# Transposing normalised rows by DMA instead of on TensorE in an attention and feed-forward kernel

## The edit

Tiles 0 to 3 stay as they were. For tiles 4 to 15 SyncE issues one DMA per tile that transposes both parts (128 x 1024 float16, 256 KB) from `x2_parts` straight into `x2T`; the eight TensorE transposes and ScalarE's copy of these tiles are gone. ScalarE's write of the next tile's high part now waits for the DMA of the tile before it, since there is still one `x2_parts`, and a block's gate and up wait for its four DMAs. SyncE issues the stores of the results from the same queue, in a fixed order.

```diff
+            def turn_x2(t):
+                sp.wait_ge(x2l_ready, t + 1)
+                sp.dma_start_transpose(row(x2T, t % (2 * TPB)).rearrange("p (a r) -> p a r", r=P),
+                                       x2_parts[:, :, :].rearrange("p a n -> p (a n)")).then_inc(x2_turned, 16)
+
+            def store(t):
                 sp.wait_ge(out_ready, t + 1)
                 sp.dma_start(batch(out, t), row(X1, t)).then_inc(out_done, 16)
+
+            turn_x2(TPB)
+            turn_x2(TPB + 1)
+            for u in range(TPB):
+                store(u)
+                if u < TPB - 2:
+                    turn_x2(TPB + u + 2)
+            for b in range(1, BLOCKS):
+                if b < BLOCKS - 1:
+                    for u in range(TPB):
+                        turn_x2((b + 1) * TPB + u)
+                for u in range(TPB):
+                    store(b * TPB + u)
...
             def x2_high(t, rows, parts, buffers=1):
                 act.wait_ge(x2_ready, t + 1)
-                wait(act, xt_done, t + 1 - buffers)
+                if isinstance(t, int) and t < TPB:
+                    wait(act, xt_done, t + 1 - buffers)
+                elif not isinstance(t, int) or t > TPB:
+                    act.wait_ge(x2_turned, t * 16 - 16 * TPB)
                 nc.scalar.activation(parts[:, 0, :], rows[:, :], ACT.Copy).then_inc(x2h_ready, 1)
...
-                        if cc == 3 and not first and not last:
-                            xt_out((b + 1) * TPB + j, at_next * TPB + j)
...
                         x2_high(TPB + u, normed[0], x2_parts)
-                        xt_out(TPB + u, at_next * TPB + u)
...
-                    pe.wait_ge(xt_ready, b * TPB + TPB)
+                    if first:
+                        pe.wait_ge(xt_ready, TPB)
+                    else:
+                        pe.wait_ge(x2_turned, b * (16 * TPB))
...
-                        if cc == PER_J - 1 and not first and not last_block:
-                            transpose_x2((b + 1) * TPB + j, x2_parts)
...
-                        if first and u == 1 and c == HC // 2 - 3:
-                            transpose_x2(TPB, x2_parts)
-                        if first and u == TPB - 1 and c == HC // 2 - 1:
-                            transpose_x2(2 * TPB - 1, x2_parts)
...
-                    if first and u in (1, 2):
-                        transpose_x2(TPB + u, x2_parts)
```

More of the change, by code:

```diff
@@ L143, in xattn_ffn @@
         s_stats2, var2_ready, rstd2_ready, x2_ready = sem("s_stats2"), sem("var2_ready"), sem("rstd2_ready"), sem("x2_ready")
+        x2_turned = sem("x2_turned")
         x2h_ready, x2l_ready, xt_done, xt_ready = sem("x2h_ready"), sem("x2l_ready"), sem("xt_done"), sem("xt_ready")
@@ L186, in _ @@
                     load(i * 2 + p, p)
-            with sp.Fori(0, TILES) as t:
+            def turn_x2(t):
[3 more added lines that the diff above has]
+            def store(t):
                 sp.wait_ge(out_ready, t + 1)
                 sp.dma_start(batch(out, t), row(X1, t)).then_inc(out_done, 16)
+            turn_x2(TPB)
[10 more added lines that the diff above has]
+                    store(b * TPB + u)
             sp.wait_ge(out_done, 16 * TILES)
@@ L366, in _, with ffn_block @@
             wt_out(LAST - 1)
-            def ffn_block(b, at_next):
+            def ffn_block(b):
                 first = isinstance(b, int) and b == 0
@@ L420, in _ @@
             nc.scalar.activation(silu_table[:, :], ones[:, :], ACT.Silu)
-            ffn_block(0, 1)
+            ffn_block(0)
             with act.Fori(1, BLOCKS - 1) as b:
-                ffn_block(b, b - 1)
-            ffn_block(BLOCKS - 1, 0)
+                ffn_block(b)
+            ffn_block(BLOCKS - 1)
         @block.vector
@@ L767, in ffn_block @@
                 first = isinstance(b, int) and b == 0
-                last_block = isinstance(b, int) and b == BLOCKS - 1
                 with pe.Fori(0, NJ) as j:
-                    pe.wait_ge(xt_ready, b * TPB + TPB)
+                    if first:
+                        pe.wait_ge(xt_ready, TPB)
+                    else:
+                        pe.wait_ge(x2_turned, b * (16 * TPB))
                     for cc in range(PER_J):
```

## The program it belongs to

```python
x = x + xattn(layernorm(x), ctx, ctx)     # x, ctx: 16 x 128 x 512, float32
    # per batch: sigmoid(Q^T K / sqrt(128)), then V times it; Q = layernorm(x), K = V = ctx
x = x + ffn(layernorm(x), w_gate_up, w_proj)   # H = 2048
    wq = ternary_quant(w)                 # groups of 64: sign pattern times the mean magnitude, bf16
    gate, up = split(x @ wq_gate_up.T)    # 512 -> 2 x 2048
    h = rms_norm(silu(gate) * up)
    ffn = h @ wq_proj.T                   # 2048 -> 512
```

## The kernel as it stood

| what | us |
|---|---|
| time, median of 3 runs (lowest, highest) | 507.44 (507.21, 508.93) |
| the profiled execution's own time | 507.25 |
| its span in the profile | 505.5 |
| TensorE matmul busy (share of the span) | 486.9 (96%) |
| VectorE busy | 313.9 (62%) |
| ScalarE busy | 219.9 (44%) |
| GpSimd busy | 194.2 (38%) |
| chain that ended last: TensorE's share | 81% |
| the same: gate and up L782, projection L803 | 33%, 23% |

### Its profile

One profiled execution on the slowest core, in us unless ns is written; L12 is line 12 of the kernel. 1 busy time (PEld: TensorE's weight loads), 2 busy tenths in 40 slices (PEclk: granted clock), 3 DMA queues, 4 the chain that ended last, 5 costly groups with the idle time before them and its releaser, 6 DMA issues.

```text
span 505.5 us, 7620 instructions
## 1 busy us (share of the span) xinstructions
PE 486.9 (96%) x2218; PEld 273.3 (54%) x2218; DVE 313.9 (62%) x521; ACT 219.9 (44%) x300; POOL 194.2 (38%) x166
## 2 busy tenths in 40 slices
PE   8999999999997888799999999999999999999997
PEld 4444445455443333488544458844446884444785
DVE  4999888898789899741577761067775104545211
ACT  3777767777865764622244440034443003333100
POOL 2222212243165666552356561045565103454300
PEclk9999999999998998999999999999999999999999
DMA  7444444432121221001000000100000000000011
GB/s 183 108 86 114 112 84 114 90 73 38 24 41 21 30 33 21 0 22 41 22 0 0 0 0 22 41 21 0 0 0 0 24 38 23 0 0 0 0 43 41
DMA packets 12432, 19.08 MB, mean 38 GB/s; under 512 B 1152, under 2 KB 5248, under 8 KB 12416
## 3 DMA queue, kind: packets, MB, share of 16 engines
q0 software_dynamic: 5504, 6.29, 8.4%
q1 hardware_dynamic: 6912, 12.59, 7.5%
HBM read 20.97 MB, written 4.19 MB: 50 GB/s over the span
## 4 chain that ended last, share of the span: by engine, by line
PE 81%; issue 7%; DVE 7%; ACT 3%; DMA 1%; POOL 1%; DVEq 0%; ACTq 0%; POOLq 0%
PE pair L782 33%; PE acc L803 23%; PE pair L702 10%; PE acc L718 10%; DVE w_q L480 3%; ACT half_b L315 1%; PE acc L693 1%; PE w_bank L710 1%; PE x_bank L728 1%; DVE w_q L485 1%; DVE h L633 1%; PE acc L745 1%; ACT silu L395 1%; DMA w_in<-w_proj 1%; PE w_bank L816 1%
## 5 line engine op out<-in xcount | busy, mean ns | idle before, releaser
L782 PE MATMUL pair<-x2T,WT 128*128 128x512 f16 (+1 forms) x1024 | 226.9, 382 | 0.0
L782 PEld LDWEIGHTS pair<-x2T,WT 128*128 x1024 | 100.2, 99 | 119.5 <-issue 4.7
L273 POOL TENSOR_TENSOR sq_acc<-sq_acc,silu 128x512 f32<-128x512 f32 x64 | 99.2, 1549 | 127.9 <-ACT silu L395 127.9
L803 PE MATMUL acc<-WpT,h_hi 128*128 128x512 f32 x256 | 101.1, 395 | 0.0
L803 PE MATMUL acc<-WpT,h_lo 128*128 128x512 f32 x256 | 99.8, 390 | 0.0
L633 DVE TENSOR_TENSOR h<-silu,pair 128x512 f32<-128x512 f32 x64 | 43.9, 686 | 52.5 <-PE pair L782 46.8
L395 ACT ACTIVATE silu<-h 128x512 f32<-128x512 f32 x64 | 40.3, 629 | 82.9 <-DVE h L633 82.9
L380 ACT ACTIVATE silu<-pair 128x512 f32<-128x512 f32 x64 | 37.9, 591 | 77.0 <-PE pair L782 77.0
L718 PE MATMUL acc<-scores,VT 128*128 128x512 f32 x128 | 58.4, 599 | 0.4 <-DVE X L454 0.4
L702 PE MATMUL pair<-C,normed 128*128 128x512 f32 x128 | 57.7, 593 | 0.0
L676 DVE SCALAR_TENSOR_TENSOR X<-acc,inv_rms,X 128x512 f32<-128x512 f32 (+1 forms) x16 | 12.0, 751 | 71.7 <-PE acc L803 66.7
(11 more groups left out here) (60 smaller groups left out, 419.5 us busy)
## 6 DMA issues: line engine op xcount, KB each, us to landing
X<-x SPq DMA_DIRECT2D x16, 256.0 KB, 2.9
C<-ctx SPq DMA_DIRECT2D x16, 256.0 KB, 2.7
w_in<-w_gate_up POOLq DMA_DIRECT2D x16, 256.0 KB, 3.9
out<-X SPq DMA_DIRECT2D x16, 256.0 KB, 2.0
w_in<-w_proj POOLq DMA_DIRECT2D x8, 256.0 KB, 4.0
```

What stands on the lines that cost most here:

```text
L273: nc.gpsimd.tensor_tensor(sq_acc[:, :], sq_acc[:, :], silu[cc % 2][:, :], ALU.add).then_inc(acc_ready, 1)
L782: last = nc.tensor.matmul(pair[p][:, side, :], w[:, k * P:(k + 1) * P], rows, start=(k == 0 and part == 0), stop=(k == KD - 1 and part == 1))
L803: last = nc.tensor.matmul(acc[u % 2][:, :], rows[:, c, u * P:(u + 1) * P], WpT[:, c, :], start=(c == 0 and part == 0), stop=(c == HC - 1 a ...
```

## Forecast, written ahead of the run

TensorE was taken to bound the kernel from block 0's projection to block 2's end; 8.3 us of idle time minus 5.4 us of transposes gave +2.9 us, so 510.3 us, between 501.5 and 525.

## Measured

Change in run time: -1.0%.

| | us |
|---|---|
| before, median of 4 runs (lowest, highest) | 507.63 (507.21, 508.93) |
| after, median of 4 runs (lowest, highest) | 502.14 (501.06, 503.38) |
| ratio, 95% interval | 0.9897 (0.9874 to 0.9919) |
| span in the profile, before and after | 505.5, 499.7 |

The kernel became faster by 5.5 us, 1.1%; the runs of one kernel scatter by about 2 us, and the interval of the ratio allows 4.1 to 6.4 us. The time is the one that the prediction gave to its other side (502.0), not the one it forecast (510.3).

What follows compares the result with a forecast made beforehand.

Steps and rivals of the forecast that it cites:

- its other side: The transposing DMA lands as fast as a plain one, within 3.9 us, nothing waits: 502.0 us; chance of faster 0.36.
- what is removed: Eight TensorE transposes per tile hold up the next matmuls by 0.45 us; twelve tiles moved give 5.4 us less.
- ScalarE does not count: ScalarE's copies go too, but ScalarE is not the limit from block 0's projection to block 2's end.
- the landing time of the transposing DMA: Landing time L of each DMA through `x2_parts`, estimated at 6 us, about twice the slower plain copy.
- stand idle for 8.3 us before block 1: With L at 6 us tile 7 lands at 249.0, against block 1's start at 240.7: TensorE idles 8.3 us.
- when the last tile of block 1, tile 7, lands: In block 0's projection: 219.36 + 3 x 1.88 + 4 L = 225.0 + 4 L us.
- The bound taken from the plain copies: Plain copies of the same 256 KB land in 2.0 to 2.9 us, the lower bound for L.
- The break-even of 3.9 us: For tiles 4 to 7, before block 1's start at 240.7, L up to 3.9 us costs nothing.
- the rule of four: For tiles 4 to 7, beyond L of 3.9 us every further microsecond of L costs four.
- some 11 us of landing are hidden for tiles 8 to 15: A tile is due only every 14.4 us there, so L is hidden up to some 11 us.
- what a stop costs afterwards: At block 1's start the prediction counted only TensorE's idle time, 8.3 us, and nothing after it.

## Afterwards

### Why the prediction was wrong

**The main cause.** The kernel became 5.5 us faster because TensorE no longer makes twelve tiles' transposes, and because the DMA that replaces them lands in 3.0 us, early enough that TensorE never waits for it. With only the transposes put back on TensorE, read by nobody, the changed kernel took 507.25 us, which is the time before (507.3 beside it); with only ScalarE's copies put back it took 502.25 us and kept the gain.

**Right: what is removed.** The prediction read 0.45 us per tile from the gap between the start of a tile's transposes and that of the next matmul, twelve times, 5.4 us. Measured were 5.5 us, with 4.1 to 6.4 in the interval. By place the two traces give 0.46 us per tile in the gate and up of blocks 1 and 2, and 0.56 in the projection of block 0, where the transposes stand among float32 matmuls: 5.9 us in all. So this term was a little small, and that the prediction's 502.0 us for a kernel in which nothing waits lies so close to the 502.14 measured is partly chance.

**Right: ScalarE does not count.** The prediction called the removal of ScalarE's twelve copies worth nothing, and with 12.1 us of them put back the time rose by 0.1 us, less than the runs scatter.

**Wrong: the landing time of the transposing DMA.** This step turned the sign. No row of the kernel before had such a DMA; its plain copies of 256 KB landed in 2.0 to 2.9 us. The prediction doubled the slower one to 6 us, with no row that called for a doubling, and from that had TensorE stand idle for 8.3 us before block 1. The DMA landed in 3.0 us (3.0 to 3.1 over twelve), and TensorE did not wait. The prediction had also worked out when the last tile of block 1, tile 7, lands: at 225.0 us plus four landings, one for each of the tiles 4 to 7. With 3.0 us that is 237.0, ahead of block 1's start, which it put at 240.7; measured were a landing at about 237.9 and a start at 240.56. Most of the 0.9 us between 237.0 and 237.9 is that a tile's two parts and the hand-overs took 2.04 us where the prediction had 1.88, three times, and that the first DMA was issued at 219.73 us and not at 219.36. The bound taken from the plain copies was the better estimate. The break-even of 3.9 us that the prediction had worked out stood 0.9 us above the measured landing, and by the slack of 2.7 us in the trace it was 3.0 + 2.7 / 4 = 3.7 us: a small margin, paid four times over if missed.

**Right: the rule of four.** The prediction said that beyond the break-even a longer landing is paid four times, since tiles 4 to 7 pass one after another through the one `x2_parts` buffer in the projection of block 0. It also said that some 11 us of landing are hidden for tiles 8 to 15, as one of them is due only every 14.4 us. Both held as far as they were tried. With every tile sent twice (about 6 us to land) TensorE stood idle for 9.0 us before block 1, where the rule gives 8.3; with every tile sent three times, about 9 us, it stood for 22.5, where the rule gives 225.0 + 36 - 240.7 = 20.3. In neither run did TensorE wait for a tile from 8 on; the bound of 11 us itself was not reached.

**Left out: what a stop costs afterwards.** The prediction counted a stop of TensorE at its length alone. With every tile sent twice the time was 514.1 us, 3.8 above what it had forecast for that landing time. After the 9.0 us stop TensorE's granted clock was 0.50 of full speed for 3.8 us and 0.85 in the mean of the next 4.2, and the stretch from block 1's first matmul to its second chunk's `silu` took 7.9 us, 2.4 longer than without the stop, where the clock was 1.00. So had the landing time been 6 us, the forecast would have been too low. The Trainium skill, TensorE: Matmul & The Clock Gate, section "What's actually happening", says that a gate lets TensorE's array run at 1.2 GHz when it has been idle and at 2.4 GHz when it is busy; the trace agrees, with 0.50 granted after the stop, the lower level, and 1.00, the upper, in the 13.81 us after that stretch.

### What to carry to other kernels

In this kernel a transposing DMA of a 128 x 1024 float16 tile within SBUF landed nearly as soon as a plain copy of the same bytes (3.0 us, beside 2.0 to 2.9), and it paid because TensorE was the limit and the tile was wanted later than that. Before moving work to a DMA, count how many landings stand in series behind one buffer: here four did, with 2.7 us of slack in all, so that less than one more microsecond of each landing would have begun to cost, four times over. Where a forecast hangs on one unmeasured time, weigh its break-even value against the nearest measured row, and don't add a factor that no row asks for.

### What the runs showed of the hardware

The transposing DMA moved its bytes fast and in small packets. The traffic of the changed kernel in the 21 us from 219 on, where the first four of the twelve tiles are sent, tiles 4 to 7 (40 slices of 0.525 us: the mean busy share of the 16 DMA engines in tenths, and GB/s):

```profile
DMA  0001992000000699900000099960000049991000
GB/s 0 0 0 32 220 205 43 0 0 0 0 0 0 133 209 294 347 16 4 8 20 0 7 212 206 347 226 0 0 0 0 0 93 215 239 386 66 0 0 0
```

The first hump is tile 4 alone: (32 + 220 + 205 + 43) x 0.525 us is the tile's 256 KB, most of it in two slices, at 205 to 220 GB/s. In slices of 0.2 us the bytes move from 221.0 to 222.4, so some 1.3 us of the 3.0 us to land are data. The DMA was issued at 219.73, so some 1.2 us pass before the first bytes, as long as SyncE's issue itself takes (1.23 us, against 0.58 for a store after it), and the landing follows the last bytes by some 0.4 us. The Trainium skill, DMA: Bandwidth & Descriptors, section "Latency and other measured facts", gives a transposing DMA an effective 261 GB/s for an access pattern with a non-contiguous middle dimension; the trace lies below that, with 220 GB/s in the fullest of the slices that hold tile 4 alone. By packets, the page of the profile counts 13824 under 512 bytes where it counted 1152 before: (13824 - 1152) / 12 = 1056 for each tile.

Not expected either: in the two runs in which TensorE had to stop, the stop cost more than its length. With every tile sent twice it stood for 9.0 us, and the stretch after it, to the `silu` of block 1's second chunk, took 7.91 us where it takes 5.47 without a stop, 2.4 us more, at a granted clock of 0.50 and then 0.85. With every tile sent three times it stood for 22.5 us, and that stretch took 271.69 - 263.37 = 8.32 us, 2.9 more, at 0.50 and then 0.78. Each is from one trace.

The landing was not 3.0 us each time. It was 3.0 to 3.1 for all twelve tiles of the changed kernel, but 4 of the 60 landings in these two runs took 3.3 to 4.7 us, for a reason that stays open.
